# Attention output kept by head, two heads per product of the output projection

### What is the reference?

```python
c_kv = x @ W_dkv                                   # (tokens, 32)
_, idx = top_k(I, 96)                              # 64 local keys and the 32 best others
value = (c_kv @ W_uv)[bi, idx]                     # 8 heads of 64
attn = softmax(scores)
out = einsum('bhlk,bhlkd->bhld', attn, value)
return out.reshape(B, L, 8 * 64) @ W_out           # (tokens, 128)
```

### What does the change do?

`OT` holds, on 64 partitions, (2, pair of heads, block, query): the even head of a pair on partitions 0 to 31, the odd one on 32 to 63. `w_vo` is laid out alike, with two heads under one another. `o_copy` writes a block with two copies, one for the even and one for the odd heads, each 32 x 64 read from PSUM with strides. `out_project` has four products with contiguous weights of 64 x 128. The two preparing steps of `w_vo` write their products to partitions 0 and 32 and copy 64 x 256 at a time.

```diff
-        w_vo = sb("w_vo", [CKV, NH, D])
+        w_vo = sb("w_vo", [2 * CKV, NH // 2, D])
...
-        OT = ot_region[0:CKV, :].rearrange("p (a b q h) -> p a b q h", a=2, b=NB, q=QB)
+        OT = ot_region[0:2 * CKV, 0:NH * P].rearrange("p (a h b q) -> p a h b q", a=2, h=NH // 2, b=NB)
...
                     for h in range(4):
-                        mm = pe.matmul(psP[0:CKV, D * h:D * (h + 1)], w_uvT[:, 4 * j + h, :], w_out[:, 4 * j + h, :],
-                                       start=True, stop=True, skip_group_check=True)
+                        at = CKV * (h % 2)
+                        mm = pe.matmul(psP[at:at + CKV, D * (h // 2):D * (h // 2 + 1)], w_uvT[:, 4 * j + h, :],
+                                       w_out[:, 4 * j + h, :], start=True, stop=True, skip_group_check=True)
...
-                    for h in range(NH):
-                        mm = pe.matmul(PX, OT[:, t % 2, :, :, h].rearrange("p b q -> p (b q)"), w_vo[:, h, :],
-                                       start=(h == 0), stop=(h == NH - 1), skip_group_check=True)
+                    for h in range(NH // 2):
+                        mm = pe.matmul(PX, OT[:, t % 2, h, :, :].rearrange("p b q -> p (b q)"), w_vo[:, h, :],
+                                       start=(h == 0), stop=(h == NH // 2 - 1), skip_group_check=True)
...
-                    act.activation(w_vo[:, 4 * j:4 * j + 4, :].rearrange("p h d -> p (h d)"), psP[0:CKV, :],
+                    act.activation(w_vo[:, 2 * j:2 * j + 2, :].rearrange("p h d -> p (h d)"), psP[0:2 * CKV, 0:2 * D],
                                    ACT.Copy).then_inc(s["w_cp"], 1)
...
-                    act.activation(OT[:, t % 2, b, :, :].rearrange("p q h -> p (q h)"), psP[0:CKV, 2 * P:3 * P],
-                                   ACT.Copy).then_inc(s["o_cp"], 1)
+                    src = psP[0:CKV, 2 * P:3 * P].rearrange("p (q h k) -> p k h q", q=QB, h=NH // 2)
+                    for k in range(2):
+                        copied = act.activation(OT[CKV * k:CKV * (k + 1), t % 2, :, b, :], src[:, k, :, :], ACT.Copy)
+                    copied.then_inc(s["o_cp"], 1)
```

### What does the profiler show before the change?

The page is one execution under the profiler, slowest core; times in us unless marked ns, Lnnn a source line. Parts: engine busy times, 40 slices in busy tenths (PEclk is TensorE's granted clock), DMA queues, the critical chain, the costliest instruction groups (busy, mean ns, idle before and its releaser), DMA issues.

```text
span 979.8 us, 17766 instructions
## 1 busy us (share of the span) xinstructions
PE 895.6 (91%) x5939; PEld 545.3 (56%) x5939; DVE 682.5 (70%) x2043; ACT 483.1 (49%) x1337; POOL 483.8 (49%) x508
## 2 busy tenths in 40 slices
PE   6877999999999999999999999999999888979784
PEld 3334566666666565666656656666668433535352
DVE  2879879697688787888898799832222466686863
ACT  5446545573546657567575575555313143244230
POOL 4664757677503677777775737774000622202110
PEclk8779989899989889799998999898989997999897
DMA  8210222112100111111111101164026200000000
GB/s 247 44 34 19 56 50 47 34 35 47 32 1 14 23 32 31 27 31 31 27 29 21 31 18 24 33 162 107 11 68 160 55 0 0 1 1 11 11 12 11
DMA packets 57721, 39.97 MB, mean 41 GB/s; under 512 B 25408, under 2 KB 48672, under 8 KB 57504
## 3 DMA queue, kind: packets, MB, share of 16 engines
q1 hardware_dynamic: 40608, 21.82, 8.7%
q0 software_dynamic: 14336, 15.72, 7.8%
q10 hardware_dynamic: 2688, 1.31, 0.5%
HBM read 33.31 MB, written 5.54 MB: 40 GB/s over the span
## 4 chain that ended last, share of the span: by engine, by line
PE 71%; DVE 12%; ACT 6%; issue 6%; DMA 2%; POOL 1%; SPq 1%; DVEq 0%; POOLq 0%; ACTq 0%
PE psK L600 7%; PE psX L777 7%; PE psI L614 6%; PE psK L703 6%; PE psP L760 4%; PE psK L691 4%; PE psS L734 4%; PE psS L1660 3%; PE psS L737 3%; PE psP L600 3%; PE psP L767 3%; PE psP L749 3%; DVE G L1835 2%; PE psM L676 2%; DVE idxf L1097 1%
## 5 line engine op out<-in xcount | busy, mean ns | idle before, releaser
L580 POOL DMA_INDIRECT G<-key_rows,idx x368 | 361.4, 982 | 211.9 <-issue 106.7
L982 ACT ACTIVATE PT<-psP 128x256 f32<-128x256 f32 x128 | 48.7, 381 | 162.6 <-PE psP L767 161.5
L600 PE MATMUL psK<-cst 128*128 128x512 bf16 x350 | 104.3, 411 | 5.0 <-ACT KT L958 5.0
L614 PE MATMUL psI<-kiT,qiT 64*128 64x512 f32 (+5 forms) x320 | 90.3, 592 | 8.4 <-ACT R L854 8.3
L1065 DVE SCALAR_TENSOR_TENSOR SC<-R,w_i,SC 128x512 f32<-128x512 f32 (+5 forms) x120 | 78.5, 654 | 5.7 <-ACT R L854 2.8
L958 ACT ACTIVATE KT<-psK 96x512 f32<-96x512 f32 x104 | 60.8, 584 | 43.7 <-PE psK L691 43.6
L1258 DVE CUSTOM_DVE_ANT_0 S<-psS,cst 128x208 f32<-128x208 f32 x128 | 47.1, 368 | 49.8 <-PE psS L737 49.8
L1095 DVE MAX8 top<-SC 128x8 f32<-128x128 f32 (+15 forms) x64 | 78.5, 1226 | 2.3
L1097 DVE FIND_INDEX8 idxf<-top,SC 128x8 uint32<-128x128 f32 (+15 forms) x64 | 78.2, 1222 | 0.0
L950 ACT ACTIVATE PR<-PR,rinv 128x208 f32<-128x208 f32 x128 | 58.1, 454 | 38.0 <-DVE rinv L1266 37.9
L854 ACT ACTIVATE R<-psI 128x512 f32<-128x512 f32 (+5 forms) x160 | 71.2, 493 | 8.8 <-PE psI L614 8.8
(11 more groups left out here) (336 smaller groups left out, 1832.6 us busy)
## 6 DMA issues: line engine op xcount, KB each, us to landing
G<-key_rows,idx POOLq DMA_INDIRECT x368, 2.5
rtmp<-idx_rows SPq DMA_DIRECT2D x24, 128.0 KB, 3.2
xslots<-zrow SPq DMA_DIRECT2D x4, 320.0 KB, 9.2
SC<-xslots SPq DMA_DIRECT2D x8, 160.0 KB, 2.5
yslots<-SC ACTq DMA_DIRECT2D x8, 160.0 KB, 2.8
V<-val_rows SPq DMA_DIRECT2D x15, 80.0 KB
xr<-in_x SPq DMA_DIRECT2D x1, 1024.0 KB, 9.7
qiT<-in_w_gate SPq DMA_DIRECT2D x4, 256.0 KB, 4.6
```

Of the source, the lines that this page charges most:

```text
L580: pool.indirect_dma_start(ring[o % RING][:, g % GPB, DR:], None, key_rows, bass.IndirectOffsetOnAxis(ap=idx[:, t, g:g + 1], axis=0),).then ...
L600: pe.matmul(ps[:, :].rearrange("p (a n) -> p a n", a=2), warm_w, warm_x, start=True, stop=True, skip_group_check=True)
L614: pe.matmul(psI[i][:, 0:w], lhs, kiT[64 * i:64 * i + 64, CH * c:CH * c + w], start=True, stop=True).then_inc(s["i_mm"], 1)
```

### How long did it take before?

| | before |
|---|---|
| time, median of 3 | 977.52 us |
| the profiled execution: time, span | 981.58 us, 979.8 us |
| TensorE products busy | 895.6 us (91%) |
| TensorE weight loads busy | 545.3 us (56%) |
| VectorE busy | 682.5 us (70%) |
| ScalarE busy | 483.1 us (49%) |
| GpSimd busy | 483.8 us (49%) |
| chain that ended last, TensorE's share | 71% |
| of that, output projection (L777) | 7% |
| mean granted TensorE clock | 0.91 of full speed |

### What happened to the run time?

Faster: a run takes 4.8% less time than it did.

The kernel after takes 933.38 us (median of ten runs, 927.01 to 937.17) against 978.96 us before: a ratio of 0.9519 (95% interval 0.9488 to 0.9549), 45.6 us less. The profiled execution has a span of 929.8 us; TensorE's products are busy for 819.7 us (88%), VectorE for 678.8 us (73%), ScalarE for 512.9 us (55%), and the mean granted clock is 0.939. TensorE's share of the chain that ended last fell from 71% to 50%, VectorE's rose from 12% to 21%, ScalarE's from 6% to 12%.

What follows compares the result with a forecast made beforehand. The prediction took TensorE to bound the attention stage: 977.5 - 51 (shorter projections) + 11 (waits on VectorE, less time for GpSimd's gathers) = 937.5 us, the second copies nearly all hidden. It predicted 938 us, 924 to 960 in 8 of 10 cases.

Steps and rivals of the forecast that it cites:

- TensorE is the limit, and the projection lies on its chain: Attention stage: TensorE busy 195.52 of 200 us; output projection 4.11 to about 0.9 us in 16 tiles, 51 us less.
- Contiguous weights will run at the pace of other products: Output projection: eight passes remain, at 0.11 us each instead of 0.257, as full 128-column passes take elsewhere.
- The second copies are hidden: ScalarE, two 64-column copies per block instead of one of 128: 19 to 32 us more over 128 blocks, nearly all hidden.
- the lower bound forecast: ScalarE's added copy time if the strided read is free: 0.15 us per block, 19 us over 128 blocks.
- Part of the gain is given back: Attention tiles: TensorE waits on VectorE's top-k for rotated keys or row minima, GpSimd's gathers get less time; 11 us together.
- 51 less 11: Whole kernel: 51 us of TensorE time saved in the projections, less 11 us for VectorE waits and GpSimd's gathers.

### Why was the prediction right?

The output projection was strided in its weights, and that made it slow. It held TensorE for 4.1 us in each of 16 tiles; with contiguous weights alone, still eight products and one copy per block, the kernel took 934.7 us, against 978.96 us before and 933.4 us with the whole change. That is the main cause of the gain: 44 of 45.6 us. The second half of the change, two heads per product, added 1.3 us on top of it, which the intervals do not tell from nothing; alone, with the stride kept, it did nearly as well (937.7 us), because either half brings the projection from 4.1 to about 2 us. A short projection gained twice: by its own length, and by the clock, which had fallen behind each long strided one.

| projection per tile | one copy per block | two copies |
|---|---|---|
| 4.1 us, strided, 16 passes | 979.0 (before) | 982.0 (the two copies overlap) |
| 4.0 or 4.4 us, contiguous, with dense products on constants in front | 960.2 (4.03 us) | 979.2 (4.43 us) |
| 1.9 to 2.0 us | 934.7 (contiguous) | 937.7 (strided) |
| 0.9 us, contiguous, 8 passes | 930.3 (odd heads not copied) | 933.4 (after) |

- **TensorE is the limit, and the projection lies on its chain: right.** The chain before ran on TensorE alone in the stretch that was read (434 to 452 us), and the projection fell from 4.11 to about 0.9 us per tile, as forecast (0.111 us a pass). 3.2 us in 16 tiles are 51 us.
- **Contiguous weights will run at the pace of other products: right.** The weight loads fell from 330 to 187 ns. With two heads per product and the stride kept they stayed at 334 ns and a pass at 0.24 us, so it is the stride and not the number of rows or products. The Trainium skill ("SBUF — State Buffer", section "Door 1: The DMA port swizzle", the note on cachelines) says that consecutive accesses in one 16-byte line run at full bandwidth and each new line costs; eight fp32 elements are 32 bytes, and the 330 against 187 ns agree with it. It also says ("TensorE: Matmul & The Clock Gate", section "LDWEIGHTS") that a load's time goes by columns and not by rows: 186 ns with 32 and 187 ns with 64 rows agree.
- **The second copies are hidden: only in part.** They took 20 us of ScalarE (two of 205 ns for one of 250), the lower bound forecast; a strided copy took about as long as a contiguous 64-column eviction (200 ns). In the time they cost about 3 us: 937.7 against 934.7 us at projections of 1.9 and 2.0 us, 933.4 against 930.3 us at 0.9 us. Where they stand, the profile shows.

The waits of TensorE from 130 to 600 us (us in total, times, longest), first of the kernel before, then of the kernel after:

```profile
PE psM L676 <- ACT Q L935: 7.1, 8, 1.3
PE psI L614 <- ACT R L854: 0.9, 2, 0.5
```

```profile
PE psI L614 <- ACT R L855: 11.8, 35, 1.4
PE psM L677 <- ACT Q L936: 10.3, 10, 1.6
```

and the chain of the kernel after, 443 to 452 us:

```profile
447.40 0.20 ACT ot_region L992
...
447.61 0.21 ACT ot_region L992
...
447.85 1.09 ACT R L855 x2
...
448.99 1.13 PE psI L614 x4
```

  The copies stand ahead of the relu that frees the banks of the index products (psI, the scores by which keys are picked). With the second copy left out of the kernel after this wait came 5 times, 3.1 us in all, and with contiguous weights and one copy 4 times, 2.6 us, not 35 times, 11.8 us. So these waits were not hidden. That the time differs by less goes with the clock in the profiled executions, 0.99 from 130 to 600 us with two copies and 0.96 with the second left out: from the end of the first projection to the end of the fourteenth TensorE idled 5 us more with two copies (28.5 against 23.4), but was busy 8 us less (444.0 against 452.4). Whether the waits keep the clock up is not shown.
- **Part of the gain is given back: right, but mostly by waits for another engine than forecast.** The forecast took 11 us off for waits on VectorE's top-k and named rotated keys and row minima as what TensorE would wait for. VectorE did become a limit in stretches, as this piece of the chain of the kernel after (474 to 490 us) shows:

```profile
481.06 0.47 DVE SC L1068
...
481.56 0.56 DVE SC L1068
...
482.15 0.56 DVE SC L1068
...
483.02 1.87 DVE top L1098
```

  But the waits that TensorE itself records between 130 and 600 us are mostly for ScalarE: 23.3 us (8.0 before), against 4.6 us for VectorE (0.3 before), of which 0.8 us are for keys and none for row minima. The effect of length shows how the pace passes to the others. From 4.03 to 1.98 us per tile, with one copy and the clock kept, 33 us of TensorE time gave 25.5 us; from 4.43 to 1.9 us, with two copies, 40 us gave 41.4 us. From about 2 to 0.9 us some 17 us gave 4.4 us with one copy and 4.3 us with two.
- **Left out: the clock.** The forecast counted only the projection's own 4.1 us. Before the change the granted clock fell to 0.50 behind each projection from 130 to 650 us, with TensorE shown busy throughout, and averaged 0.92 over 130 to 600 us; after, 0.99. With the projection held at 4.03 us per tile by dense products on constants, one copy as before, and the clock kept, the kernel took 960.2 us: 19 us less than before at nearly equal length. The windows from the end of the first projection to the end of the fourteenth, 13 tiles with the same work, bear this out (kernel before; projection held at 4.03 us; kernel after):

```profile
140.96:660.43 519.47, 509.14 (x3909) 325.71 (x3909) 413.09 (x1159) 309.41 (x940) 338.39 (x346) 0.92 0.17 35
140.51:636.10 495.59, 483.52 (x4026) 297.02 (x4026) 412.29 (x1159) 308.07 (x940) 337.43 (x343) 0.99 0.19 36
137.20:609.70 472.50, 443.98 (x3805) 273.03 (x3805) 412.04 (x1167) 334.28 (x1048) 338.37 (x341) 0.99 0.18 36
```

  The first number behind the length is TensorE's busy time. At nearly the same length of the projection TensorE is busy for 25.6 us less, and its idle time hardly changes (10.3 and 12.1 us). In the kernel after it is busy for 65 us less than before: some 42 us are the projection's own (3.2 us in 13 tiles), the other 23 us lie in products that the change did not touch, and its idle time rises by 18 us. The measured 45.6 us are therefore not 51 less 11: the clock added to the 51, and waits took back more than 11. Two missed terms stood against each other, and that 938 us came so close to 933.4 us is in part luck.

With dense products and two copies (979.2 us) the kernel is 19 us slower than with dense products and one copy (960.2 us), though the clock is 0.99 in both. In the same 13 tiles the difference is 17.2 us: TensorE is busy for 7.8 us more, 5.2 of them in a projection that is 0.4 us longer, and idles for 9.4 us more, of which the waits on the relu (10.9 us in 34 waits against 2.6 us in 4) make 8.3. So at an equal clock the second copies show in the time. How the gain divides between length and clock in a kernel with two copies stays open: no run has the long strided projection together with copies that do not overlap.

### What carries over to other kernels?

Look at the time of one weight load before counting products: 330 against 187 ns for the same 128 columns meant a strided read, and a layout by head in the one copy that existed already gave 44 of 45.6 us. Price a slow stretch of TensorE with the clock of the microseconds behind it, not only with its own length. When the engine at the limit gets shorter, the last microseconds bring less (here 77% or more of the part above 2 us per tile, about a quarter of the part below), so a second improvement on the same piece has to be priced against the engines that it now waits for.

### What did the runs show that was not expected?

TensorE's granted clock fell to 0.50 at the end of sixteen strided passes (0.257 us each, 4.1 us) although the profile shows products in every microsecond. It did not fall behind the projection that was as long but dense (4.03 us, clock 1.00), and only now and then behind shorter ones: between 130 and 650 us in 1 of 14 with eight strided passes (1.9 us), behind 3 of 14 with sixteen contiguous ones (2.0 us), behind none with eight contiguous ones. Why it falls there is not shown. Writing the two halves of a block to partitions 0 to 31 and 32 to 63 from the same 32 partitions of PSUM, with a stride of eight elements in the read, took 205 ns per copy, about as much as a contiguous eviction of 64 columns (200 ns). But the second of these copies did not overlap the first (0.41 us a pair), while two copies to the same 32 partitions did (0.31 us a pair).
